# A Mamba layer's scans over pairs of states, with u on GpSimd and B and C spread by DMA

**Profiler page.** How to read it: one execution, slowest core, us unless ns; L and a number is a source line. 1 busy time by engine, 2 the same in 40 slices (tenths; PEclk the granted TensorE clock), 3 DMA queues, 4 the chain that set the end, 5 groups by cost and what they waited for, 6 DMA issues and landing times. The chain is left out here.

```text
span 5893.8 us, 55128 instructions
## 1 busy us (share of the span) xinstructions
PE 4612.4 (78%) x14273; PEld 2260.9 (38%) x14288; DVE 3170.0 (54%) x4919; ACT 1929.8 (33%) x3258; POOL 1475.1 (25%) x1108
## 2 busy tenths in 40 slices
PE   4646523387786887967799999999998578999996
PEld 2223211122222322322355455455454445555553
DVE  7883386629859559397454454453553472222222
ACT  1221244433343243332353353353452102222221
POOL 1110035305325135053000000000000055665663
PEclk8778767668989979989999999999999579999998
DMA  1002400010000000000300100100000207888876
GB/s 51 21 7 99 154 8 29 22 66 0 22 0 0 22 0 0 22 0 14 120 1 22 37 1 22 37 1 22 29 1 20 110 1 184 193 203 199 200 148 154
DMA packets 158707, 330.19 MB, mean 56 GB/s; under 512 B 11440, under 2 KB 46896, under 8 KB 155312
## 3 DMA queue, kind: packets, MB, share of 16 engines
q1 hardware_dynamic: 115504, 227.23, 11.7%
q0 software_dynamic: 43008, 100.69, 8.8%
HBM read 239.01 MB, written 88.87 MB: 56 GB/s over the span
## 5 line engine op out<-in xcount | busy, mean ns | idle before, releaser
L1195 PE MATMUL ps<-mb_ln_xn,ident 128*128 128x512 f32 x1024 | 593.1, 691 | 311.0 <-DVE mb_ln_xn L1234 310.4
L1081 POOL TENSOR_TENSOR mb_db<-mb_u,mb_bcs 128x2048 f32<-128x2048 f32 x128 | 578.3, 4519 | 1017.3 <-DVE mb_u L1222 640.6
L1228 DVE TENSOR_TENSOR_SCAN ps<-ps,mb_db 128x512 f32<-128x512 f32 x512 | 620.2, 1212 | 19.1 <-POOL mb_db L1081 19.1
L1832 POOL TENSOR_SCALAR rt_at_row<-rt_count,rt_slot_row 128x128 f32<-128x128 f32 x128 | 83.0, 666 | 2039.8 <-DVE rt_entry L2071 2039.3
L1130 ACT ACTIVATE ps<-mb_dt,mb_neg_a 128x512 f32<-128x512 f32 x512 | 353.4, 691 | 570.1 <-DVE ps L1228 570.0
L2326 PE MATMUL ps<-sp_w_gu,sp_xgT 128*128 x1536 | 529.2, 488 | 1.6 <-issue 0.8
L1195 PEld LDWEIGHTS ps<-mb_ln_xn,ident 128*128 128x128 f32 x1024 | 177.0, 207 | 722.6 <-DVE mb_ln_xn L1234 652.5
L1556 PE MATMUL ps<-ca_pT,ca_v 128*128 128x512 f32 (+3 forms) x1024 | 410.9, 526 | 0.6 <-ACT ca_pT L1453 0.5
L1442 ACT ACTIVATE ca_prob<-ps,ca_ntop,ca_q_scale 128x640 f32<-128x640 f32 (+3 forms) x256 | 267.4, 1045 | 418.7 <-DVE ca_ntop L1643 342.9
L2344 PE MATMUL ps<-sp_w_d,sp_hidT 96*128 x768 | 361.2, 593 | 0.0
L2255 POOL DMA_INDIRECT out_rows<-sp_y,sp_out_idx x192 | 308.1, 1605 | 176.7 <-POOL sp_out_idx L2249 161.9
(11 more groups left out here) (390 smaller groups left out, 7575.5 us busy)
## 6 DMA issues: line engine op xcount, KB each, us to landing
sp_w_gu<-in_guT SPq DMA_DIRECT2D x64, 768.0 KB, 6.8
sp_w_d<-in_downT SPq DMA_DIRECT2D x64, 384.0 KB, 8.8
sp_parts<-out_rows SPq DMA_DIRECT2D x8, 1024.0 KB, 7.4
tm_x_rows<-in_x SPq DMA_DIRECT2D x4, 1024.0 KB, 5.3
residual<-tm_x SPq DMA_DIRECT2D x4, 1024.0 KB, 4.4
ma_ln_xn<-residual SPq DMA_DIRECT2D x4, 1024.0 KB, 6.5
ma_memoryT<-in_ctxT SPq DMA_DIRECT2D x4, 1024.0 KB, 5.3
ma_memory<-in_ctx SPq DMA_DIRECT2D x4, 1024.0 KB
```

The source lines that it names most:

```text
L1081: pool.tensor_tensor(db[k % 2][:, :, :], u[:, d % 2, :].rearrange("p (a t) -> p a t", a=1).to_broadcast([P, 4, T]), bcs[:, 4 * g:4 * g + 4 ...
L1195: pe.matmul(ps[:, d % 2, :], ident, hc[:, k % 4, :], start=(n == 0), stop=(n == NS - 1)).then_inc(summed, 1)
L1228: dve.tensor_tensor_scan(ps[:, 4 + k % 3, :], ps[:, 2 + k % 2, :], db[k // 4 % 2][:, k % 4, :], 0.0, ALU.mult, ALU.add).then_inc(scanned, 1)
```

**Timings so far.**

| what | value |
|---|---|
| time, median of 3 (lowest to highest) | 5894.11 us (5874.98 to 5899.65) |
| profiled execution, its own time / its span | 5895.6 us / 5893.8 us |
| the four batches' scans, first and last start | 1337.9 us and 2755.2 us |
| scans (L1228): busy, of 512 | 620.2 us, 1212 ns each |
| products with C (L1234): busy, of 512 | 341.3 us, 667 ns each |
| u = dt*hs on VectorE (L1222): busy, of 32 | 84.7 us, 2648 ns each |
| GpSimd's u*B (L1081), four states each, of 128 | 578.3 us, 4519 ns each |
| TensorE's spreading products (L1174), of 256 | 190.3 us, 903 ns each |
| ScalarE exp(a dt) (L1130), of 512 | 353.4 us, 691 ns each |
| TensorE's input matmuls (L1155): 64 in one run | 27.73 us, clock 1.00 |
| ScalarE on 128x2048 (Abs, Exp, Ln) / a table load | 1.91 us / 1.28 us |
| last convolution of batches 0 and 1 ends | 1241.9 us and 1648.7 us |
| first scan of batches 0 and 1 starts | 1337.88 us and 1721.45 us |
| granted clock, 1259-1325 us / 1400-1570 us | 0.52 / 0.93 |

**Reference program.**

```
DI, N, R, K = 1024, 16, 128, 4                     # channels, states, rank of dt, taps
proj = einsum('blh,eh->bel', x, Win); hs, gate = proj[:, :DI], proj[:, DI:]
hs = silu(conv4(hs) + bconv)                       # causal, per channel
ssm_p = einsum('bdl,pd->blp', hs, Wx)
dt_in, Bm, Cm = ssm_p[..., :R], ssm_p[..., R:R+N], ssm_p[..., R+N:]
dt = softplus(einsum('blr,dr->bld', dt_in, Wdt) + bdt)
dA  = exp(-exp(A_log) * dt)                        # per channel and state
dBu = dt * Bm * hs
h = dA_t * h + dBu_t;  y_t = sum over n of h * C_t # scan over the 512 tokens
y = (y + hs * D) * silu(gate);  out = x + y @ Wout.T
```

**Modification.** A unit is now a pair of states: one scan of 1,024 elements runs over two PSUM banks, whose first elements of exp(a dt) are kept at zero, so that the second state starts afresh. The exponentials of a unit (two instructions) fill one of two pairs of banks; the scan's output is a single pair, banks 6 and 7, so product k comes directly before scan k+1 in VectorE's order. The product overwrites u*B in a ring of six units, from which TensorE sums. u is made by GpSimd. B and C are stored to DRAM (64 KB) and read back, each row to all 128 partitions, by eight DMAs of 1 MB a batch; the 32 spreading products and their moves are gone. `POOL_UNITS` is empty, so that every product with C is VectorE's.

```diff
+SLOTS = 6
+POOL_UNITS = ()
...
-        ln = Columns(st, ps, ident, eps, xT)
+        ring = st.sb("ring", [P, SLOTS, 2, T])
+        ln = Columns(st, ps, ident, eps, xT, xn=ring[:, 4:6, :, :].rearrange("p s n t -> p (s n) t"))
...
-        db = [st.sb("db0", [P, 4, T]), st.sb("db1", [P, 4, T])]
-        soft = db
-        x = db[0]
-        hc = ln.xn
+        soft = [ring[:, 2 * g:2 * g + 2, :, :].rearrange("p s n t -> p (s n) t") for g in range(2)]
+        x = soft[0]
...
+        PU = NS // 2
+        NU = DC * PU
+        NP, NV = len(POOL_UNITS), PU - len(POOL_UNITS)
+        def weighted_before(k, pool_side):
+            return sum((j % PU in POOL_UNITS) == pool_side for j in range(k))
+        def slot(k):
+            return ring[:, k % SLOTS, :, :]
+        def da(k):
+            return ps[:, 2 + 2 * (k % 2):4 + 2 * (k % 2), :]
...
+            def spread(b):
+                sp.wait_ge(ssm_moved, 1 + 2 * b + 1)
+                sp.dma_start(bc_rows[b], bc).then_inc(bc_stored, 16)
+                sp.wait_ge(bc_stored, 1 + 16 * (b + 1))
+                for g in range(NS // 4):
+                    for n in (4 * g, NS + 4 * g):
+                        sp.dma_start(bcs[:, n:n + 4, :],
+                                     bc_rows[b, n:n + 4, :].rearrange("(o n) t -> o n t", o=1)
+                                     .to_broadcast([P, 4, T])).then_inc(bcs_in[g], 16)
...
-                pool.wait_ge(ssm_moved, 1 + NB * b + NB)
-                for d in range(DC):
+                def times_hs(d):
+                    pool.wait_ge(dt_ready, 1 + 2 * b + 2)
+                    pool.tensor_tensor(u[:, d % 2, :], dt[:, d, :], hs[:, d, :], ALU.mult).then_inc(u_ready, 1)
+                def times_b(q):
+                    d, g = q // 4, q % 4
+                    if d == 0:
+                        pool.wait_ge(bcs_in[g], 1 + 32 * (b + 1))
                     pool.wait_ge(u_ready, 1 + DC * b + d + 1)
-                    for g in range(NS // 4):
-                        k = 4 * d + g
...
+                    pool.wait_ge(summed, 1 + NU * b + max(2 * q + 2 - SLOTS, 0))
+                    s = 2 * q % SLOTS
+                    pool.tensor_tensor(ring[:, s:s + 2, :, :].rearrange("p s n t -> p (s n) t"),
+                                       u[:, d % 2, :].rearrange("p (a t) -> p a t", a=1).to_broadcast([P, 4, T]),
+                                       bcs[:, 4 * g:4 * g + 4, :], ALU.mult).then_inc(db_ready, 1)
...
+                times_hs(0)
+                for q in range(NU // 2):
+                    times_b(q)
+                    if q % 4 == 2 and q // 4 + 1 < DC:
+                        times_hs(q // 4 + 1)
+                    if q:
+                        times_c(q - 1)
+                times_c(NU // 2 - 1)
...
-                for k in range(NB):
-                    act.wait_ge(ssm_psum, 1 + NB * b + k + 1)
-                    bank = ps[:, 2 + k % 4, :]
-                    src, dst = ((bank, dt_in), (bank[0:2 * NS, :], bc), (bank, bcs[:, max(k - 2, 0), :]))[min(k, 2)]
+                for k, (src, dst) in enumerate(((ps[0:2 * NS, 2, :], bc), (ps[:, 3, :], dt_in))):
+                    act.wait_ge(ssm_psum, 1 + 2 * b + k + 1)
                     act.activation(dst, src, ACT.Copy).then_inc(ssm_moved, 1)
-                    if k >= 3 and k % 2 == 1 and (k - 3) // 2 < DC:
-                        d = (k - 3) // 2
...
                 for d in range(DC):
-                    for n in range(NS):
-                        k = NS * d + n
...
+                    act.wait_ge(dt_psum, 1 + DC * b + d + 1)
+                    act.activation(dt[:, d, :], ps[:, 6 + d % 2, :], ACT.Identity, bias=bdt[:, d:d + 1]).then_inc(dt_z, 1)
+                for g in range(2):
+                    act.wait_ge(dt_z, 1 + DC * b + 4 * (g + 1))
+                    act.activation(soft[g], dt[:, 4 * g:4 * g + 4, :], ACT.Abs).then_inc(dt_abs, 1)
+                for g in range(2):
+                    act.wait_ge(dt_abs, 1 + 2 * b + g + 1)
+                    act.activation(soft[g], soft[g], ACT.Exp, scale=-1.0).then_inc(dt_e, 1)
+                for g in range(2):
+                    act.wait_ge(dt_e, 1 + 2 * b + g + 1)
+                    act.activation(soft[g], soft[g], ACT.Ln, bias=1.0).then_inc(dt_log, 1)
+                act.wait_ge(da_cleared, 1 + b + 1)
+                act.wait_ge(a_ready, 2)
+                for k in range(NU):
+                    d, j = k // PU, k % PU
+                    act.wait_ge(dt_ready, 1 + 2 * b + d // 4 + 1)
+                    act.wait_ge(scanned, 1 + NU * b + max(k - 1, 0))
+                    for i in range(2):
+                        last = act.activation(da(k)[:, i, 1:], dt[:, d, 1:], ACT.Exp,
+                                              scale=neg_a[:, d, 2 * j + i:2 * j + i + 1])
+                    last.then_inc(da_ready, 1)
+                    if j == 4:
+                        act.wait_ge(gate_psum, 1 + DC * b + d + 1)
+                        act.activation(gate[:, d, :], ps[:, (d + 1) % 2, :], ACT.Copy).then_inc(gate_moved, 1)
...
-                for k in range(NB):
-                    pe.wait_ge(ssm_moved, 1 + NB * b + max(k - 3, 0))
...
+                for k, (lo, hi) in enumerate(((RK, RK + 2 * NS), (0, RK))):
+                    for c in range(DC):
+                        last = pe.matmul(ps[0:hi - lo, 2 + k, :], w_x[:, c, lo:hi], hs[:, c, :],
+                                         start=(c == 0), stop=(c == DC - 1))
                     last.then_inc(ssm_psum, 1)
-                    if k >= 3 and k % 2 == 1 and (k - 3) // 2 < DC:
-                        d = (k - 3) // 2
...
+                pe.wait_ge(ssm_moved, 1 + 2 * b + 2)
+                for d in range(DC):
+                    pe.wait_ge(dt_z, 1 + DC * b + max(d - 1, 0))
+                    pe.matmul(ps[:, 6 + d % 2, :], w_dt[:, d * P:(d + 1) * P], dt_in,
+                              start=True, stop=True).then_inc(dt_psum, 1)
                 for d in range(DC):
                     pe.wait_ge(y_read, 1 + DC * b + max(d - 1, 0))
-                    for n in range(NS):
-                        if n == 4:
-                            pe.wait_ge(gate_moved, 1 + DC * b + d)
-                            pe.wait_ge(dt_z, 1 + DC * b + DC)
+                    pe.wait_ge(gate_moved, 1 + DC * b + d)
+                    for j in range(PU):
+                        if j == 2:
+                            pe.wait_ge(y_read, 1 + DC * b + d)
                             for h in range(HC):
-                                last = pe.matmul(ps[:, 7, :], w_in[:, h, DI + d * P:DI + (d + 1) * P], xT[:, h, :],
-                                                 start=(h == 0), stop=(h == HC - 1))
+                                last = pe.matmul(ps[:, (d + 1) % 2, :], w_in[:, h, DI + d * P:DI + (d + 1) * P],
+                                                 xT[:, h, :], start=(h == 0), stop=(h == HC - 1))
                             last.then_inc(gate_psum, 1)
-                        k = NS * d + n
-                        pe.wait_ge(hc_ready, 1 + NU * b + k + 1)
-                        pe.matmul(ps[:, d % 2, :], ident, hc[:, k % 4, :],
-                                  start=(n == 0), stop=(n == NS - 1)).then_inc(summed, 1)
+                        k = PU * d + j
+                        if j in POOL_UNITS:
+                            pe.wait_ge(weighted_p, 1 + NP * DC * b + weighted_before(k + 1, True))
+                        else:
+                            pe.wait_ge(weighted_v, 1 + NV * DC * b + weighted_before(k + 1, False))
+                        for i in range(2):
+                            last = pe.matmul(ps[:, d % 2, :], ident, slot(k)[:, i, :],
+                                             start=(j == 0 and i == 0), stop=(j == PU - 1 and i == 1))
+                        last.then_inc(summed, 1)
...
-            def times_hs(b, d):
-                dve.tensor_tensor(u[:, d % 2, :], dt[:, d, :], hs[:, d, :], ALU.mult).then_inc(u_ready, 1)
+            def by_vector(k):
+                return k % PU not in POOL_UNITS
             def scan(b, k):
                 dve.wait_ge(da_ready, 1 + NU * b + k + 1)
-                dve.wait_ge(db_ready, 1 + NU // 4 * b + k // 4 + 1)
-                dve.wait_ge(hc_ready, 1 + NU * b + max(k - 2, 0))
-                dve.tensor_tensor_scan(ps[:, 4 + k % 3, :], ps[:, 2 + k % 2, :], db[k // 4 % 2][:, k % 4, :], 0.0,
+                dve.wait_ge(db_ready, 1 + NU // 2 * b + k // 2 + 1)
+                if by_vector(k):
+                    dve.wait_ge(weighted_v, 1 + NV * DC * b + weighted_before(k, False))
+                db = slot(k).rearrange("p n t -> p (n t)")
+                h = ps[:, 6:8, :].rearrange("p n t -> p (n t)") if by_vector(k) else db
+                dve.tensor_tensor_scan(h, da(k).rearrange("p n t -> p (n t)"), db, 0.0,
                                        ALU.mult, ALU.add).then_inc(scanned, 1)
             def times_c(b, k):
```

(120 more changed lines are left out.)

**Forecast.** VectorE was taken to bound the scans, idling ahead of them. From 5894 us, 55 came off in the scans and 90 ahead of them, giving 5749; the prediction was 5750 us, range 5700 to 5805.

**Outcome.** Change in run time: -2.5%.

The changed kernel takes 5738.27 us (median of four runs, 5736.84 to 5747.28) against 5887.84 us for the kernel before (median of four): a ratio of 0.975, 95% interval 0.9725 to 0.9775. The spans of the profiled runs are 5736.2 and 5893.8 us, 157.6 us apart: the kernel before took 5870 to 5900 us in its executions, and the profiled one is near the top of that.

What follows compares the result with a forecast made beforehand.

Steps and rivals of the forecast that it cites:

- Ahead of the scans, -90 us: From last convolution to first scan: shorter by 18 us in each of three batches and 36 in the first.
- the 55 us that were taken for the new stretch: Ahead of the scans: new length taken per batch, from 43 to 64 us of DMA beside about 50 of softplus chain.
- -18 us in each of three batches: Ahead of the scans: saving in every batch but the first, from batch 1's 73 us to 55.
- 30 to 51 us: Ahead of the scans: time for 8 MB of DMA, by two 4 MB loads, begun some 13 us in.
- about 50: Ahead of the scans: us for the remaining softplus chain, from projection and dt through ScalarE and VectorE to GpSimd.
- In the scans, -55 us: VectorE's scans, all batches: pairs cost 7 us a batch, moving u saves 21, net -14 us a batch.
- dependent neighbours leave about 0.03 us: VectorE's scans: gap between instructions that need the one before, giving 2.28 + 1.21 + 0.06 = 3.55 us a pair.
- u off VectorE, -21 us a batch: Scans: products for u leave VectorE for GpSimd, seven of 2.86 us and a first of 0.7.
- The pairs, +7 us a batch: VectorE's scans: two states take 3.55 us as a dependent pair against 3.44 us now with overlapping neighbours.
- Slow reads of the same DRAM rows by all partitions: Spreading DMA: at 90 GB/s, 8 MB take 93 us, time about 5960 us; chance of slower 0.04.

**Why the prediction held in its total and missed in two of its terms.**

The main cause of the faster time is that TensorE no longer spreads B and C ahead of the scans. That stretch, in which VectorE has nothing to do, fell from 95.9, 72.8, 96.0 and 72.7 us in the four batches to 48 or 49 us in each, 143.4 us of the 157.6 between the profiled spans (149.6 between the medians). With only this part of the change in the kernel before (B and C spread by DMA, one scan for each state, u on VectorE), the time was 5749.7 us, where the kernel before took 5878.2 beside it. With the same new order of the work ahead of the scans but the 32 products left on TensorE, it was 5889.2 us. These two kernels differ by 139.5 us, and their stretches ahead of the scans by 137.1 us (329.7 and 192.6): it is the spreading itself (TensorE's products, and ScalarE's moves that wait for them), not the order.

The prediction was 5750 us (5700 to 5805), and 5738.3 was measured. It was the sum of two terms, which missed in opposite directions.

- *Ahead of the scans, -90 us; measured -143.4.* The direction and the mechanism were right, the size was off in three steps. First, a slip in the sum: the 55 us that were taken for the new stretch save 41 of batch 0's 96, and 36 were written (5 us). Second, "-18 us in each of three batches" took batch 1's 73 us for batches 2 and 3 as well, but batch 2 had taken 96.0 us (23 us). In the kernel before, TensorE's granted clock tells the two kinds of batch apart (a row has the stretch, its length, the busy time of TensorE and of the other engines, then the granted clock, the DMA engines' share and GB/s; the second and third rows are batch 1):

```profile
1262.00:1331.00 69.00, 68.93 (x76) 22.10 (x74) 3.31 (x2) 35.42 (x46) 0.00 (x0) 0.50 0.00 0
1650.00:1694.00 44.00, 43.32 (x90) 14.57 (x89) 0.00 (x0) 18.80 (x30) 0.00 (x0) 0.96 0.00 0
1695.00:1721.00 26.00, 18.00 (x21) 6.16 (x19) 5.28 (x3) 21.14 (x24) 4.17 (x1) 0.50 0.00 0
2054.00:2123.00 69.00, 68.94 (x76) 22.10 (x74) 3.31 (x2) 35.41 (x46) 0.00 (x0) 0.50 0.00 0
```

  In batches 0 and 2 most of the spreading ran at 1.2 GHz (0.50), though TensorE was busy 68.9 of 69 us; in batch 1 most of it had 2.4 GHz (0.96). Third, "30 to 51 us" for the 8 MB of DMA was taken from two weights of 4 MB (14.9 and 25.6 us to landing). The 8 MB went at 418 to 428 GB/s in batch 0 and took some 20 us. The Trainium skill puts the ceiling of the 16 ports of SBUF at 435 GB/s (page "DMA: Bandwidth & Descriptors", section "Where 436 GB/s comes from"), and the trace comes close to it. The same section has the HBM side bind transfers between HBM and SBUF at about 358 GB/s; that did not hold here, where one core ran, and the measurement decides. So the chain of softplus is last, not the DMA: the 55 us taken became 48 or 49 (26 us over four batches), close to the "about 50" that the prediction gave that chain.
- *In the scans, -55 us; measured -19.8.* The step that failed is "dependent neighbours leave about 0.03 us". It holds between scan and product (0.03 us), not between product and scan, where it was 0.10 to 0.13 us. That makes some 23 us over 256 pairs; the two instructions are also 3.52 us long together and not the 3.49 estimated (8 us), so that a pair takes about 3.67 us and not 3.55. Of the 35 us missed the rest is mostly the first product for u of each batch, 0.7 us, which was counted here and lies ahead of the scans. The 0.03 had been read from convolutions that wait for one semaphore; the scan waits for three, and the wait for its product stood in an instruction of its own. With the two other waits put ahead of the product the gap was 0.03 us, the pair 3.59 us, and the time 5713.2 us. What in the sequencer costs the time is not shown beyond that.
- *u off VectorE, -21 us a batch: the right step, a little large.* With u moved and no pairs, the scans of a batch fell from 246.7 to 228.3 us (18.4), and the time from 5749.7 to 5676.8 us. One of the eight products for u, 0.7 of the 21 us, had not been in the scans, and in that kernel VectorE waits twice for 0.69 us in the scans of a batch (once in the last).
- *The pairs, +7 us a batch: too little.* They cost 13.2 us a batch (241.5 against 228.3), and the kernel without them was 61.4 us faster than the changed one. The longer instructions save fixed cost, as was said (2298 ns against twice 1212, 1224 against twice 667, 0.24 us a pair), but the old order, kept with single states, saved more, because no instruction waited for its neighbour: two states took 3.43 us. In the traces independent neighbours start 0.08 to 0.09 us before the end of the one ahead, dependent ones 0.03 us after it at best. The Trainium skill says that the next VectorE instruction doesn't start until the pipeline is empty, that one that isn't held starts earlier, and that a semaphore costs nothing extra (page "VectorE: DVE Perf Modes", section "The DRAIN you can't avoid"). The traces bear out the first for dependent neighbours and the second for independent ones; the third they do not bear out for the scans of the changed kernel, where moving two waits took 0.1 us from each link, and the measurement decides.
- *Slow reads of the same DRAM rows by all partitions,* the way to a slower kernel, at 90 GB/s, a rate that no run shows: it did not occur, with 418 to 428 GB/s measured.

So it was luck that the total came within 12 us: an underrated gain ahead of the scans made up for an overrated one within them.

**What to carry to other kernels.**

Where an engine spreads rows over partitions while the bounding engine stands idle, a store of 64 KB and eight broadcast reads of 1 MB took some 20 us of DMA beside work that was needed anyway, and saved 24 to 48 us a batch. Before merging two instructions into one, see whether the order in which independent instructions alternate survives: here it did not, and the merging saved 0.24 us a pair and lost 0.48. In a chain of dependent instructions, put the waits that have long been met ahead of the instruction before, so that the dependent one itself carries the wait that is still open: it gave 25 us over 256 links. And read the stretch to be shortened in every batch, not in one.

**What the hardware showed that had not been expected.**

- TensorE ran at a granted clock of 0.50 (1.2 GHz) for 69 us in which it was busy 68.9 us, with products of 32 rows by 128 columns and eight of dt between them; in the scans of the changed kernel, busy 100.6 of 160 us, the clock was 1.00. In batch 1 the same spreading had 0.96 over 44 us, and 0.50 over the 26 us behind them. What made the batches differ is not known.
- Eight DMAs that each read 8 KB of DRAM into all 128 partitions ran at 418 to 428 GB/s in batch 0 (up to 437 in a stretch of 5 us of batch 3), as fast as the fastest such stretch of the rest of the program (436).
- A VectorE product of 512 elements from two tiles of SBUF took 2.92 to 2.94 us in the 28 cases of the kernel before in which GpSimd worked during 2.4 us of it, and 0.69 us in the four in which GpSimd was idle. GpSimd does it in 1.27 us. That GpSimd's work is the cause was not tested by itself.
